# Low parts of the probabilities two tiles at a time, on VectorE and GpSimd by turns

## The edit

Two tiles' low parts are made by one instruction of 128x1024; pairs 0, 2, 4, ... are VectorE's and pairs 1, 3, 5, ... GpSimd's. The last four tiles are VectorE's: a pair and two single tiles. LAG goes from 5 to 6 and P_BUFS from 9 to 10, an even number, so that a pair lies in adjacent buffers. With LAG, ROW_BEFORE goes from 8 to 9. A pair is issued where the low part of its second tile stood, and both of its products wait for it.

```diff
-P_BUFS = 9
+P_BUFS = 10
-LAG = 5
+LAG = 6
...
-def by_pool(n):
-    return n % 2 == 1 and n < STEPS - 1
-
-
-def low_count(n):
-
-    return n // 2 + 1 + (n == STEPS - 1)
+LOW_GROUPS = [(n, n + 2) for n in range(0, STEPS - 2, 2)] + [(n, n + 1) for n in range(STEPS - 2, STEPS)]
+
+
+def low_group(n):
+    return min(n // 2, len(LOW_GROUPS) - 2) + (n == STEPS - 1)
+
+
+def by_pool(g):
+    return g % 2 == 1 and g < len(LOW_GROUPS) - 2
+
+
+def low_count(g):
+
+    return sum(by_pool(h) == by_pool(g) for h in range(g + 1))
...
             def products(n):
-                pe.wait_ge(s_plo if by_pool(n) else s_lo, low_count(n))
+                g = low_group(n)
+                pe.wait_ge(s_plo if by_pool(g) else s_lo, low_count(g))
...
             def low_part(n):
-                if 0 <= n < STEPS and not by_pool(n):
-                    dve.wait_ge(s_exp, n + 1)
-                    dve.tensor_tensor(prob_lo[:, n % P_BUFS, :], prob[:, n % P_BUFS, :], prob_hi[:, n % P_BUFS, :, 1],
-                                      ALU.subtract).then_inc(s_lo, 1)
+                if not 0 <= n < STEPS:
+                    return
+                first, end = LOW_GROUPS[low_group(n)]
+                if n == end - 1 and not by_pool(low_group(n)):
+                    bufs = slice(first % P_BUFS, first % P_BUFS + end - first)
+                    dve.wait_ge(s_exp, end)
+                    dve.tensor_tensor(prob_lo[:, bufs, :], prob[:, bufs, :], prob_hi[:, bufs, :, 1], ALU.subtract
+                                      ).then_inc(s_lo, 1)
... (the same for GpSimd, with by_pool and s_plo)
```

## What the kernel has to compute

```
Q = rope(layernorm(x) @ Wq)          # 16 heads of 64
K = rope(ctx @ Wk); V = ctx @ Wv     # 4 heads of 64, shared by 4 query heads each
scores = Q @ K.T * 64**-0.5 + rel_pos_bias[:, clip(|i - j|, 0, 383)]
scores = where(mask, scores, -1e9)
x = x + (softmax(scores) @ V) @ Wo
x = x + tanh(layernorm(x) @ weight @ aux_weight1 @ aux_weight2 + bias)
```

## Where the time went without the edit

| | |
|---|---|
| time, median of 3 | 370.15 us (369.08 to 370.3) |
| profiled execution: its time | 370.19 us |
| its span, slowest core (3) | 368.4 us; the others 358.9 to 367.1 us |
| busy: PE / DVE / ACT / POOL | 306.3 / 295.8 / 228.2 / 198.2 us |
| granted TensorE clock, core 3 | 0.950 of full speed, mean |

### One profiled run, no edit

One profiled execution on the slowest core, in us unless ns is written; L12 is line 12 of the kernel. 1 busy time (PEld: TensorE's weight loads), 2 busy tenths in 40 slices (PEclk: granted clock), 3 DMA queues, 4 the chain that ended last, 5 costly groups with the idle time before them and its releaser, 6 DMA issues.

```text
span 368.4 us, 6859 instructions; the slowest of 8 cores (358.9 to 368.4 us)
## 1 busy us (share of the span) xinstructions
PE 306.3 (83%) x2536; PEld 185.2 (50%) x2536; DVE 295.8 (80%) x493; ACT 228.2 (62%) x410; POOL 198.2 (54%) x182
## 2 busy tenths in 40 slices
PE   2378897799997489999799878889978997999994
PEld 1275453445532145565456444555645654666672
DVE  3467797689999758899948995996998998488654
ACT  4138664255631179897469677658967864558764
POOL 2008887578995544454526535445635543498740
PEclk9759998889999799999989999999999999999998
DMA  6983288997676664295110029412005200000000
GB/s 165 260 284 94 64 204 184 260 295 218 182 223 154 161 166 119 34 268 129 42 34 2 1 43 270 89 44 61 3 2 132 98 2 1 4 2 2 2 2 7
DMA packets 26513, 39.61 MB, mean 108 GB/s; under 512 B 7312, under 2 KB 18320, under 8 KB 26416
## 3 DMA queue, kind: packets, MB, share of 16 engines
q1 hardware_dynamic: 26480, 39.18, 40.2%
HBM read 28.79 MB, written 5.15 MB: 92 GB/s over the span
## 4 chain that ended last, share of the span: by engine, by line
DVE 28%; PE 15%; issue 9%; ACT 6%; DMA 5%; SPq 0%; DVEq 0%; ACTq 0%
DVE best L342 8%; DVE prob_lo L1241 7%; DMA table_words<-bias_scr 5%; PE s_ps L1083 4%; PE s_ps L1090 4%; PE o_ps L1101 4%; DVE s_ps L1234 4%; ACT prob L1182 3%; DVE tops L331 3%; DVE near_sum L327 3%; ACT seen_words L314 2%; PE o_ps L1103 2%; DVE best L353 2%; PE a_ps L281 1%; PE a_ps L1120 1%
## 5 line engine op out<-in xcount | busy, mean ns | idle before, releaser
L1325 POOL TENSOR_TENSOR prob_lo<-prob 128x512 bf16<-128x512 f32 x101 | 114.0, 1131 | 111.6 <-ACT prob L1182 111.4
L1182 ACT ACTIVATE prob<-s_ps 128x512 f32<-128x512 f32 x204 | 122.5, 617 | 56.1 <-PE s_ps L1090 34.1
L1241 DVE TENSOR_TENSOR prob_lo<-prob 128x512 bf16<-128x512 f32 x103 | 86.6, 845 | 27.4 <-ACT prob L1182 26.8
L1101 PE MATMUL o_ps<-values,prob 128*128 128x129 f16 x816 | 98.8, 222 | 1.5 <-DVE prob_lo L1241 0.5
L1103 PE MATMUL o_ps<-values,prob_lo 128*128 128x65 f16 x816 | 93.4, 194 | 0.0
L281 PE MATMUL a_ps<-k_slot,q_seek 128*128 128x512 f16 (+1 forms) x208 | 74.9, 386 | 20.3 <-DVE tops L331 8.1
L1101 PEld LDWEIGHTS o_ps<-values,prob 128*128 128x128 bf16 x816 | 76.2, 98 | 27.6 <-issue 2.7
L1103 PEld LDWEIGHTS o_ps<-values,prob_lo 128*128 128x128 bf16 x816 | 74.0, 99 | 23.3 <-issue 1.1
L1083 PE MATMUL s_ps<-q_hihi,k_slot 128*128 128x512 f16 x204 | 79.1, 389 | 7.6 <-ACT prob L1182 5.3
L1090 PE MATMUL s_ps<-q_low,k_slot 128*128 128x512 f16 x204 | 78.5, 387 | 0.3 <-ACT q_low L295 0.3
L314 ACT ACTIVATE seen_words<-a_ps 128x512 bf16<-128x512 f32 x90 | 55.9, 643 | 0.4 <-PE a_ps L281 0.2
(11 more groups left out here) (127 smaller groups left out, 294.9 us busy)
## 6 DMA issues: line engine op xcount, KB each, us to landing
table_words<-bias_scr SPq DMA_DIRECT2D x16, 512.0 KB, 7.9
tab<-in_cs_k SPq DMA_DIRECT2D x13, 512.0 KB, 5.8
ctxT<-in_ctxT SPq DMA_DIRECT2D x6, 512.0 KB, 9.7
k_slot<-k_scr SPq DMA_DIRECT2D x24, 128.0 KB, 3.6
k_slot<-k_scr SPq DMA_DIRECT2D x12, 256.0 KB, 8.2
k_scr<-k_slot SPq DMA_DIRECT2D x8, 256.0 KB, 3.0
table_words<-in_wq SPq DMA_DIRECT2D x2, 512.0 KB, 14.7
k_slot<-k_slot SPq DMA_DIRECT2D x8, 128.0 KB, 2.6
```

The costliest lines, as they stand in the source:

```text
L1101: pe.matmul(acc, prob_hi[:, n % P_BUFS, rows, 1], values[:, t, u, :], start=(place == 0 and r % 2 == 0), stop=False, skip_group_check=True)
L1182: act.activation(prob[:, n % P_BUFS, :], s_ps[:, n % S_BUFS, :], ACT.Exp, scale=1.0 / SCALE).then_inc(s_exp, 1)
L1241: dve.tensor_tensor(prob_lo[:, n % P_BUFS, :], prob[:, n % P_BUFS, :], prob_hi[:, n % P_BUFS, :, 1], ALU.subtract).then_inc(s_lo, 1)
L1325: pool.tensor_tensor(prob_lo[:, n % P_BUFS, :], prob[:, n % P_BUFS, :], prob_hi[:, n % P_BUFS, :, 1], ALU.subtract).then_inc(s_plo, 1)
```

## Forecast, written ahead of the run

VectorE was taken to set the pace while the search runs, TensorE after 310 us. 7 us of holds less 3 us saved gave 4 us more: 374 us, range 366 to 383.

## Measured

Slower: a run takes 1.5% more time than it did.

The kernel after takes 375.57 us (median of 4, 373.86 to 376.18) against 369.78 us before (median of 4); ratio 1.0148, 95% interval 1.0113 to 1.0183. The forecast was 374 us.

What follows compares the result with a forecast made beforehand.

Steps and rivals of the forecast that it cites:

- The two engines shut each other out: VectorE and GpSimd operations reading both operands from SBUF exclude each other; a join takes 1.52 us instead of 0.68 us.
- Size of the hold, 7 us: In the search, GpSimd's longer holds on VectorE cost at worst 21 us; a third of that, 7 us, was taken.
- After 310 us TensorE is the limit and little moves: After 310 us in the kernel, TensorE limits instead of VectorE, so the change moves little there; no size given.
- Saving by fewer instructions, 3 us: 50 fewer VectorE instructions, 0.07 us fixed each, save 3.5 us, 2.6 us in the search; GpSimd may save 0.1 us a pair.
- Lag and buffers grow together, so the slack stays what it was: A tile's slack against its product stays about what it was, as lag and buffers grow together; no cost was summed.
- A cycle of four tiles loses 1.35 us to GpSimd's one hold instead of 0.8 us to its two: In the search, VectorE's loss per four-tile cycle goes from 0.8 to 1.35 us, some 38 times: at worst 21 us.
- The rival that fewer, longer holds collide less often: Fewer collisions, fixed costs removed on two engines and the extra tile of lead give 366 us; chance of faster 0.30.

## Afterwards

### Why the prediction was right, and where a step of it failed

**Main cause.** The change is slower because GpSimd's instruction over two tiles holds VectorE off for about 2 us at a time (it lasts 1.89 us at its shortest, 2.03 us in the mean on core 0). With GpSimd's pair made by two instructions in the same place, and all else of the change kept, the kernel took 1.0028 times the time before (0.9978 to 1.0078) in place of 1.0148 (1.0113 to 1.0183). The part of the kernel in which the tiles are worked off (median of cores 0 to 3, one trace each) fell from 229.4 to 223.5 us, against 225.4 us before the change. With four instructions the ratio was 0.9871 (0.9808 to 0.9935).

**The two engines shut each other out: right.** The prediction read this from a join of 1.52 us, beside 0.68 us for the same shape, that ended 0.55 us after GpSimd's instruction. After the change one join took 2.38 us and ended 0.54 us after GpSimd's. The Trainium skill, "SBUF — State Buffer", section "SBUF: two separate sides", has the rule: VectorE and GpSimd share a pair of ports under an exclusive lock, taken for a whole instruction, and an operation of VectorE with two SBUF inputs needs it against a GpSimd operation that reads SBUF. By that, the trace agrees: the joins and the low parts were stretched, while VectorE's operations that read PSUM stayed at 0.68 us (the reductions) and 0.75 us (the bias).

**Size of the hold, 7 us: about right, with luck.** Between kernels with the same order, it measured 5.9 us with VectorE's pair in one instruction and 6.3 us with it in two, in that part of one trace each. In the timed ratios it is 1.0148 / 1.0028, 1.2% or 4.4 us. But the 7 us were a worst case of 21 us cut to a third, and no row stood behind the third.

**"After 310 us TensorE is the limit and little moves": right.** The last unit, with no search beside it, took 39.30 us before and 39.19 us after on core 0.

**Saving by fewer instructions, 3 us: right.** VectorE's joined instruction measured 3.8 and 3.4 us in the traces, and 2.3 us by the ratios of two kernels (1.0089 with both pairs in two instructions, 1.0028 with VectorE's joined). VectorE lost 50 instructions, as said, and GpSimd 51; a pair saved GpSimd 0.19 us (2 x 1.04 less 1.89), not 0.1 us.

**"Lag and buffers grow together, so the slack stays what it was", with no term in the sum: failed.** A kernel with the deeper lead and the pairs' order, but no instruction over two tiles, took 1.0089 times the time before (1.0057 to 1.0122), which is 3.3 us, and 226.9 us in the part with the tiles, 1.5 us over. With the deeper lead alone, and single tiles as before, the median span of cores 0 to 3 was 367.1 us in three executions, against 364.8 us in eleven of the kernel before: +2.3 us. So most of the missing term seems to be the lead. The trace of core 0 shows where: six tiles of lead move the end of the search one tile forward. VectorE's search work doesn't shrink with it, so the first unit's stretch with a search beside it stays at about 57 us (57.00 before, 56.73 with the lead alone), and the tile is worked off behind it, in 8.40 us instead of 7.45 us. No run moved the row of maxima alone, so this path is read from the traces and not shown by an edit. By the ratios the three steps are +3.3 us (lead and order), -2.3 us (VectorE's longer instruction) and +4.4 us (GpSimd's hold), together +5.5 us; by the part with the tiles +1.5, -3.4 and +5.9 us, together +4.0 us. Such sums close by construction, as each step is the difference of two measured kernels. The forecast had 0, -3 and +7 us: its +4 us came near the measured +5.8 us because the missing term and a hold taken somewhat too large partly made up for each other.

**"A cycle of four tiles loses 1.35 us to GpSimd's one hold instead of 0.8 us to its two": failed as a comparison with before.** On core 0, I took the low parts, joins and output scaling of VectorE (L1241 or L1253, L342 or L349, and the scaling by `den`) less their count times the shortest of each shape. Before, 37.3 us of VectorE's busy time was such waiting, and after, 34.8 us: it didn't grow. By my count in the timelines there were some 73 stretched instructions of 0.5 us each before and some 40 of 0.9 us after, so a long hold cost less than the forecast had, and two short ones more. The rival that fewer, longer holds collide less often was right in that, but not in the outcome, because the fair comparison is the same order with short instructions: 28.1 us of waiting with GpSimd's pair in two, and 19.8 us in four. Pairing, with its deeper lead, would have taken 9 us of waiting away, and GpSimd's long instruction put 7 of them back.

**What stays open.** VectorE's waiting fell by 9 us from before to GpSimd's pair in two, yet the part with the tiles only by 1.9 us (225.4 to 223.5 us). Part is probably the lead. Another is that VectorE now sits idle for scores in front of the bias, 10.9 us on core 0 in both paired kernels and 4.7 us before. That this wait comes from low parts being made only after every second tile fits the 10.5 us with both pairs in two and the 5.6 us with the lead alone, but the chain from one to the other wasn't tried. Nor did a run split GpSimd's instruction with single tiles and the old lead, so how much of the gain with four instructions needs the pairs is open.

### What to carry to other kernels

Where VectorE and GpSimd both read two operands from SBUF, count how long each instruction shuts the other out, and not only the fixed cost that a longer one saves. Join instructions on the engine that sets the pace (2 to 4 us here), and split them on the helper (4 to 6 us here, and 3 to 6 us more by splitting again, from 1.0028 to 0.9871 of the time before), until the helper's own added time shows up, as it did in the last unit (43.49 us with GpSimd's pair in four, 39.19 us with it in one). An instruction that the change doesn't touch, here the join at 0.68 us alone, is the meter for this: its mean over its shortest duration is the wait.

### What the runs showed that I had not expected

- GpSimd's shortest durations were 605 ns for 128x256, 1.04 us for 128x512 and 1.89 us for 128x1024, so about 0.2 us of each is fixed; in four pieces its low parts took 151.5 us in place of 101.6 us (200 times the shortest would be 121 us; the rest looks like waiting for VectorE), and the kernel was 1.3% faster than before.
- The wait isn't only for operations with two tensors. One of the four scalings of the row of maxima, a VectorE instruction of 128x4 from SBUF with constants, took 1.63 us after the change, where the shortest took 0.18 us. A pair of GpSimd's ran beside it from 310.18 to 313.11 us, and it ended 0.03 us after that (core 0):

```profile
L374 DVE TENSOR_SCALAR negmax<-top x4: 175/705/1631, 127.9 to 311.5; 128x4 f16<-128x4 f32 x4
...
311.51 1.63 DVE L374 TENSOR_SCALAR negmax<-top 128x4 f16<-128x4 f32 x1
...
310.18 2.93 POOL L1341 TENSOR_TENSOR prob_lo<-prob 128x1024 bf16<-128x1024 f32 x1 [4.06 <-ACT prob L1190]
```

- The total of waiting on an engine can stay the same while the kernel gets slower; the comparison that showed the cost was between kernels with the same order of work.
